# First expert loop: layer one and the turning of normalised rows in alternation by tile

**Trace summary.** One profiled execution on the slowest core, in us unless ns is written; L12 is line 12 of the kernel. 1 busy time (PEld: TensorE's weight loads), 2 busy tenths in 40 slices (PEclk: granted clock), 3 DMA queues, 4 the chain that ended last, 5 costly groups with the idle time before them and its releaser, 6 DMA issues. The chain is left out here.

```text
span 1505.6 us, 23332 instructions
## 1 busy us (share of the span) xinstructions
PE 1231.2 (82%) x7464; PEld 958.2 (64%) x7464; DVE 674.7 (45%) x1808; ACT 446.8 (30%) x1059; POOL 265.9 (18%) x307
## 2 busy tenths in 40 slices
PE   6847996595499858835999999296787999999998
PEld 5626664375398826735989999134555444479998
DVE  3463554655111154451111111468244743669990
ACT  1313443132032313302323323133133413335530
POOL 1134444131312211241111111231211000000000
PEclk8967999587599956757999999698598999999999
DMA  7632784100578620034877785113101221212221
GB/s 242 197 98 89 221 263 133 55 2 3 181 249 267 224 73 1 1 114 163 278 263 250 273 271 184 47 24 54 10 1 55 85 77 63 77 64 84 65 83 42
DMA packets 85690, 185.51 MB, mean 123 GB/s; under 512 B 17383, under 2 KB 49355, under 8 KB 79342
## 3 DMA queue, kind: packets, MB, share of 16 engines
q1 hardware_dynamic: 78078, 168.42, 35.4%
q0 software_dynamic: 7104, 14.56, 2.8%
q10 hardware_dynamic: 432, 1.57, 0.3%
HBM read 159.29 MB, written 25.21 MB: 123 GB/s over the span
## 5 line engine op out<-in xcount | busy, mean ns | idle before, releaser
L2300 PE MATMUL ps<-kan_basis,kan_w 128*128 128x512 f32 x384 | 166.5, 596 | 8.9 <-DVE kan_basis L2280 8.9
L2308 PEld LDWEIGHTS ps<-kan_w,kan_basis 128*128 128x128 f32 x1024 | 166.4, 190 | 1.0 <-issue 1.0
L2308 PE MATMUL ps<-kan_w,kan_basis 128*128 128x192 f32 x1024 | 166.8, 326 | 0.3 <-PE ps L2308 0.3
L2280 DVE SCALAR_TENSOR_TENSOR kan_basis<-kan_knot,kan_spline 128x1024 f32<-128x1024 f32 (+1 forms) x112 | 107.2, 999 | 75.8 <-PE ps L2300 71.5
L2300 PEld LDWEIGHTS ps<-kan_basis,kan_w 128*128 128x128 f32 x384 | 73.5, 192 | 101.4 <-issue 101.4
L1430 PE MATMUL ps<-m_h,m2e_w 128*128 128x128 f32 x1152 | 132.4, 276 | 4.6 <-issue 4.0
L1430 PEld LDWEIGHTS ps<-m_h,m2e_w 128*128 128x128 f32 x1152 | 130.5, 192 | 7.0 <-issue 6.0
L1269 DVE COPY m2e_xsT<-ps 128x128 f32<-128x128 f32 x36 | 10.2, 283 | 172.8 <-PE ps L1258 172.8
L1460 ACT ACTIVATE m_h<-ps,m2e_w 128x128 f32<-128x128 f32 x144 | 41.0, 368 | 135.5 <-PE ps L1430 135.5
L1286 POOL DMA_INDIRECT rows_y_out<-m2e_y,m2e_y_at x36 | 34.5, 958 | 232.6 <-DVE m2e_y L1281 227.1
L1090 POOL DMA_INDIRECT slots_x_out<-xn,m_slots x56 | 61.0, 1089 | 78.8 <-DVE m_slots L1029 62.7
(11 more groups left out here) (498 smaller groups left out, 2284.2 us busy)
## 6 DMA issues: line engine op xcount, KB each, us to landing
m2e_w<-in_e_w SPq DMA_DIRECT2D x36, 1154.0 KB, 7.5
m1e_w<-in_e_w SPq DMA_DIRECT2D x24, 576.0 KB, 5.2
kan_w<-in_kan_w SPq DMA_DIRECT2D x12, 1024.0 KB, 4.9
kan_w<-in_kan_w SPq DMA_DIRECT2D x16, 768.0 KB, 4.2
m0e_w<-in_e_w SPq DMA_DIRECT2D x32, 336.0 KB, 3.9
m0e_w<-in_e_w SPq DMA_DIRECT2D x32, 291.0 KB, 3.6
m1e_w<-in_e_w SPq DMA_DIRECT2D x24, 387.0 KB, 4.4
m2e_w<-in_e_w SPq DMA_DIRECT2D x36, 258.0 KB, 2.7
```

The lines of the kernel that those rows point to most:

```text
L2280: dve.scalar_tensor_tensor(basis[:, b % RING, 0:n], knot[:, u, 0:n], ROUND + k, spline[:, u, 0:n], ALU.is_equal, ALU.mult).then_inc(s_basi ...
L2300: mm = pe.matmul(T.ps[:, 4 * half + j, :], w[:, i % WRING, k * HID + j * P:k * HID + (j + 1) * P], basis[:, b % RING, 0:HALF], start=start ...
L2308: mm = pe.matmul(T.ps[:, 4 * half + t, 0:D], basis[:, b % RING, c * HALF + t * P:c * HALF + (t + 1) * P], w[:, i % WRING, (2 * k + c) * D: ...
```

**Starting point.**

| | before |
|---|---|
| median of 3 runs | 1508.35 us (1508.3 to 1509.2) |
| profiled execution | 1507.55 us, span 1505.6 us |
| granted TensorE clock, mean of the span | 0.864 |
| PE busy, whole span | 1231.2 us (82%) |
| ACT busy, whole span | 446.8 us (30%) |
| DVE busy, whole span | 674.7 us (45%) |
| read from HBM, written | 159.29 MB, 25.21 MB |
| loads of the loop's weights (m0e_w) | 32 of 336 KB, 32 of 291 KB |

**Task.**

```python
scores = xf @ gate_w + gate_b            # 16 experts, expert 0 is shared
topv, topi = jax.lax.top_k(probs, 3)
...
h = jnp.einsum('td,edh->eth', xf, fc1_w) + fc1_b[:, None, :]     # 192 -> 384
h = jax.nn.gelu(h, approximate=False)
mu = h.mean(-1, keepdims=True)
var = h.var(-1, keepdims=True)
h = (h - mu) * jax.lax.rsqrt(var + LN_EPS) * ln_w[:, None, :] + ln_b[:, None, :]
y = jnp.einsum('eth,ehd->etd', h, fc2_w) + fc2_b[:, None, :]     # 384 -> 192
out = jnp.einsum('te,etd->td', combine, y)
```

**Patch.** A helper cuts a step to one tile of the pair. TensorE's list now goes by tile: layer one of the first tile, turning of the normalised rows of the first tile of the pair ahead, layer one of the second tile, turning of the second. ScalarE's list goes the same way: GELU, scaling, GELU, scaling. The other engines' lists are unchanged.

```diff
+def one_of(n, body):
+
+    return lambda eng, at, tiles: body(eng, at, tiles[n:n + 1])
...
-        return {"pe": [(2, turn_h), (1, layer1), (0, S["turn_x"]), (2, layer2)],
-                "act": [(2, scale_h), (1, gelu)],
+        return {"pe": [(1, one_of(0, layer1)), (2, one_of(0, turn_h)), (1, one_of(1, layer1)),
+                       (2, one_of(1, turn_h)), (0, S["turn_x"]), (2, layer2)],
+                "act": [(1, one_of(0, gelu)), (2, one_of(0, scale_h)), (1, one_of(1, gelu)), (2, one_of(1, scale_h))],
                 "dve": [(1, moments), (0, S["copy_x"]), (1, normalise), (2, S["copy_y"])],
                 "pool": [(1, inverse_root), (2, S["store_y"])], "dve_first": dve_first, "late_weights": 1,
                 "layer1_done": (s_1, 1)}
```

**Estimate beforehand.** TensorE paced the first expert loop at 6.46 us a turn; afterwards the transfer engines would hold it near 5.9 us. Some 15 turns gaining 0.55 us made about 8 us, giving 1500.2 us, range 1497.0 to 1505.0.

**Outcome.** Run time went down by 0.62%.

| | before | after |
|---|---|---|
| median of 6 runs | 1507.51 us (1498.28 to 1509.20) | 1497.28 us (1492.22 to 1498.40) |
| ratio after / before, 95% interval | | 0.9938, 0.9917 to 0.9959 |
| span of the profiled execution | 1505.6 us | 1495.7 us |
| first layer one to last layer two of the loop | 110.5 us (141.7 to 252.2) | 101.3 us (142.4 to 243.7) |
| 13 turns in the middle, one turn | 84.05 us, 6.465 us | 78.42 us, 6.03 us |

The kernel is about 10 us faster. The spans of the first expert loop are from the first matmul of layer one to the start of the last one of layer two; the turns in the middle are counted from 158.03 to 242.08 before and from 155.66 to 234.08 after, by the weight loads that open a turn.

A forecast was written before the change was run, and what follows sets the result against it.

The forecast's parts named there:

- The main cause: First expert loop: layer one of one tile, 1.3 us, ahead of the turning covers TensorE's idles of 0.68 and 0.24 us.
- ScalarE's new wait: Layer two's second product in the first expert loop waits for the second tile's scaling, 0.1 to 0.2 us.
- TensorE alone: First expert loop: by TensorE's work and the new wait, a turn takes about 5.7 us, a gain of 0.75 us.
- The step that failed: First expert loop: transfer engines, already 87% to 90% busy, hold a turn near 5.9 us.
- the 0.75 us a turn: First expert loop: gain if TensorE alone set the turn, from 6.46 to about 5.7 us; transfers don't allow all of it.
- the 5.9 us: First expert loop: the length of turn at which the transfer engines were expected to hold it.
- the bound by bytes: First expert loop: at the same bytes a turn can't fall below 0.88 x 6.46 = 5.7 us.
- The size of the gain: First expert loop: some 15 turns of 16 pairs gain 0.55 us each, about 8 us, all on the path.

**Why the prediction was right, and where a step of it was wrong.**

The kernel was forecast at 1500.2 us, 1497 to 1505 us, and faster; it took 1497.28 us, a ratio of 0.9938 (0.9917 to 0.9959) to before.

**The main cause, as forecast.** Before, TensorE's weight loads idled 0.92 us in each turn (a pair of tiles) of 6.465 us until VectorE had normalised the rows that TensorE turns next. With layer one of the next pair's first tile ahead of that turning, both idles went, and the mean turn took 6.03 us. In the loop that made 5.6 us over 13 turns, and the whole loop went from 110.5 to 101.3 us. It takes both engines and the cut by tile: with TensorE's new order alone a turn took 7.12 us and the kernel was slower, 1.0063; with ScalarE's alone 6.60 us; with both orders changed by the pair and not by the tile 6.62 us, the wait having only moved ahead of layer two.

**ScalarE's new wait, as forecast.** The prediction's sum had 0.1 to 0.2 us for layer two's second half waiting on the second scaling; it waits 0.18 us. TensorE alone was to turn in about 5.7 us; 5.74 to 5.81 us was measured in the turns without a further wait.

**The step that failed: what holds the turn near 5.9 us.** The prediction said that the transfer engines, 87% to 90% busy before, would hold it. They didn't. Of the 0.75 us a turn that TensorE's own work left to gain by the prediction, 0.43 us came. Some 0.07 us of the rest is that 5.7 us was a little low. The other two parts are:

- The branch of the device loop. At the start of a new round, every second turn, the weight loads stand idle 0.21 to 0.47 us for no semaphore, and TensorE's sequencer takes the loop's branch (0.21 us) just ahead of it. That is about 0.1 us a turn in the mean. The wait for normalised rows had covered it.
- SyncE, which issues a turn's six transfers in 6.4 us without waiting for anything. It falls behind by half a microsecond a turn until the lead of the four buffers is used up; then x and weights come late, and the last turns grow to 6.22, 6.42 and 6.72 us. That is 0.14 us a turn in the mean.

With 54% of the bytes in the reloads the transfer engines were at most 59% busy, and TensorE waited for x more than ever, as SyncE took 7.0 us a turn. With the same bytes in five transfers in place of six the late turns went and the mean turn was 5.89 us, with the engines 97% to 98% busy from 200 to 230 us; SyncE then took 5.92 us a turn. The whole kernel gained nothing by it, 1497.41 us. So the 5.9 us came out nearly right for a wrong reason: at 6.03 us a turn the bound by bytes that the prediction worked out, 5.7 us a turn, wasn't what held the loop. It isn't far off either, as 97% to 98% of 5.89 us are 5.7 to 5.8 us.

The Trainium skill, in "DMA: Bandwidth & Descriptors", section "Issuing engines are not separate DMA queues", says that transfers from several engines share the same 16 DMA engines and that issuing from more than one saves only the time of issue, "which is usually small relative to the DMA itself". Beside one transfer this trace agrees: a transfer takes some 1.1 us of SyncE's time (6.4 us for six) and lands 2.7 to 4.1 us after its issue in the median. But the transfers overlap and SyncE's work on them doesn't, so 6.4 us for six were too long for a turn of 5.9 us.

**The size of the gain, in part luck.** About 8 us were forecast in the loop, 15 turns at 0.55 us; 9.2 us were measured, though a turn in the middle gained only 0.43 us. The parts are 5.6 us in 13 turns (0.43 us each), 2.4 us in the first full turn (8.10 to 5.74 us), 0.7 us ahead of it and 0.5 us behind. Of the first turn's, some 1.6 us are the clock: TensorE's granted clock was 0.83 in the mean of 150 to 160 us before, and 1.00 after. That turn took 8.10 us before against 6.47 us for the later ones, when TensorE had just waited 2.5 us for normalised rows. So the gain by removed waits is nearer 7.6 us, which is an estimate. Whether the new order raises the clock sooner is open: of the five profiled executions in which TensorE does layer one ahead of the turning, four had 1.00 there and the one with x in one transfer 0.83; the three with its old order had 0.83, 0.83 and 0.66.

**The rest of the kernel.** It isn't touched and isn't constant. From the routing of the second expert block to that of the third the profiled executions took 282.2 us before and 275.1 us after, and from there to the end 855.1 and 861.2 us. Other executions of kernels that are the same there gave 275.6 to 281.7 and 854.6 to 860.2 us. In the profiled pair these happen to cancel; the interval of the ratio covers 6 to 13 us.

**What to carry to other kernels.**

Before you move work ahead of a wait, follow the other engine's order of work as well: the same order on TensorE gave a slower kernel with ScalarE's list unchanged, and the swap by pair gave no shorter turn, as layer two then waited for the scaling of the whole pair. When a loop gets faster, look at the queue that issues its transfers: count its pace in the trace by the start times of one line, turn by turn, since buffers hide a queue that is slightly too slow for several turns. Look too whether the queue waits for anything: here it didn't before the change either, a sign that it had nothing to spare. A high busy share of the transfer engines isn't yet a bound: after 87% to 90% before, 97% to 98% was reached with TensorE waiting for no transfer.

**What the runs showed of the hardware.**

- SyncE took 6.4 us to issue six transfers of 96 to 336 KB (two of x, four of weights) without a wait. The six issuing instructions took 0.33 to 0.36 us each, the reading of the expert's number 0.27 us for each weight transfer. One transfer of x in place of two brought it to 5.92 us, enough to end its lag.
- Weight transfers of 64 rows in place of 112 and 128 took longer to issue, 4.45 to 4.6 us for four against 3.87 to 3.98 us, though they landed sooner (2.7 and 3.1 us against 3.7 and 4.1 us in the median). The issuing instruction took 0.48 us against 0.34 us. The cause is open.
- The branch of the device loop took 0.21 us on TensorE's sequencer, and with no other wait there its weight loads stood idle 0.21 to 0.47 us.
- The 16 transfer engines ran at 0.97 to 0.98 busy and 291 to 294 GB/s over 20 us, with no wait for a transfer on TensorE.
- TensorE was at half its clock (1.2 of 2.4 GHz) up to 154 us or later in some executions and at full clock by 150 us in others, with the same order of work on TensorE, at a cost of about 1.6 us.
